# Column look-ups of a graph kernel's segment stages: four matmuls of 32 weight columns in place of two of 64

## The edit

`cols` gets a parameter `runs`, the number of matmuls into which the 128 weight columns of a tile and plane are cut. The edge stages keep two of 64 columns; the segment stages ask for four of 32, each into its own 32 partitions. The first two read the moving columns of the first half's column block, the last two those of the second half's. What is computed, the order of the groups and all waits stay.

```diff
-            def cols(t, g, first=False):
+            def cols(t, g, first=False, runs=2):
...
                 for i, k in enumerate(GROUPS[g]):
                     if k >= MT:
                         continue
+                    w = P // runs
                     for pl in range(NPL):
-                        for half in range(2):
-                            at = (pl * NB + 2 * k + half) * C
-                            mm = pe.matmul(bank[half * S:(half + 1) * S, i * C:(i + 1) * C],
-                                           oct_[:, k * P + half * S:k * P + (half + 1) * S], tab[:, at:at + C],
-                                           start=(i == 0 and pl == 0), stop=True, skip_group_check=True)
+                        for j in range(runs):
+                            lo = j * w
+                            at = (pl * NB + 2 * k + lo // S) * C
+                            mm = pe.matmul(bank[lo:lo + w, i * C:(i + 1) * C], oct_[:, k * P + lo:k * P + lo + w],
+                                           tab[:, at:at + C], start=(i == 0 and pl == 0), stop=True, skip_group_check=True)
                 return mm
...
-                        cols(t, g).then_inc(z_ps, 1)
+                        cols(t, g, runs=4).then_inc(z_ps, 1)
```

## The computation

```python
for l in range(3):                                   # L0: features x, row = src, col = dst
    f1 = relu(x[row] @ nb_W[l] + nb_b[l])
    f2 = relu(x[col] @ self_W[l] + self_b[l])
    h = relu(concatenate([f1, f2], axis=1) @ att1_W[l] + att1_b[l])
    mask = clip(sigmoid((h @ att2_W[l] + att2_b[l])[:, 0]) * (ZETA - GAMMA) + GAMMA, 0.0, 1.0)
    rowsum = segment_sum(mask, row, n) + 1e-06
    d_inv_sqrt = clip(rowsum ** (-0.5), 0.0, 10.0)
    vals = mask * d_inv_sqrt[row] * d_inv_sqrt[col]
    x = segment_sum(vals[:, None] * x[col], row, n)  # segment stage
    out = out + x
x = layernorm(x0 + out)
...
w = deg_inv_sqrt[row] * deg_inv_sqrt[col]            # L1
h = segment_sum(features[col] * w[:, None], row, n) @ weight + bias   # segment stage
x = layernorm(x + relu(h))
```

## Baseline

| | before |
|---|---|
| median of 3 runs | 9884.43 us (9882.12 to 9893.85) |
| profiled execution | 9872.45 us, span 9870.7 us |
| mean granted TensorE clock | 0.927 |
| TensorE matmuls busy | 8067.9 us (82%), 306,604 matmuls |
| TensorE weight loads busy | 7571.3 us (77%) |
| VectorE busy | 7946.9 us (81%) |
| ScalarE busy | 3112.4 us (32%) |
| GpSimd busy | 3648.6 us (37%) |
| L1040, all look-ups | 201,684 matmuls, 3979.6 us busy |
| L1149, scatters | 39,200 matmuls, 2148.9 us busy |

### Profiler output for the unedited kernel

How to read it: one execution, slowest core, us unless ns; L and a number is a source line. 1 busy time by engine, 2 the same in 40 slices (tenths; PEclk the granted TensorE clock), 3 DMA queues, 4 the chain that set the end, 5 groups by cost and what they waited for, 6 DMA issues and landing times. The chain is left out here.

```text
span 9870.7 us, 755429 instructions
## 1 busy us (share of the span) xinstructions
PE 8067.9 (82%) x306604; PEld 7571.3 (77%) x306604; DVE 7946.9 (81%) x13926; ACT 3112.4 (32%) x6110; POOL 3648.6 (37%) x4194
## 2 busy tenths in 40 slices
PE   0112278888887999899997999999998899959996
PEld 0112168888886999799997999889998899959995
DVE  9998488888887888777777888777777788878885
ACT  0010056666664444300001444310001344424441
POOL 0001700000003777500001888610000688847772
PEclk9755589999998999999998999999999999979996
DMA  1000267777765555466665555466766555545552
GB/s 28 0 0 16 49 200 224 228 226 225 228 225 156 169 169 168 133 205 210 211 210 170 170 169 171 140 188 210 210 209 184 163 170 169 168 112 168 168 168 69
DMA packets 983352, 1593.44 MB, mean 161 GB/s; under 512 B 249462, under 2 KB 732602, under 8 KB 982878
## 3 DMA queue, kind: packets, MB, share of 16 engines
q1 hardware_dynamic: 954104, 1563.61, 53.4%
q0 software_dynamic: 29152, 28.55, 1.3%
HBM read 1308.71 MB, written 283.01 MB: 161 GB/s over the span
## 5 line engine op out<-in xcount | busy, mean ns | idle before, releaser
L1040 PE MATMUL bank<-tab,extra 128*64 128x64 bf16 x201684 | 3979.6, 197 | 400.4 <-DMA extra<-one_hots 229.4
L1040 PEld LDWEIGHTS bank<-tab,extra 128*64 128x64 fp8e4 x201684 | 3724.9, 112 | 578.1 <-issue 515.8
L746 POOL TENSOR_TENSOR planes<-planes 128x448 f32<-128x448 f32 (+1 forms) x2744 | 2596.3, 949 | 727.1 <-DVE planes L1804 633.7
L1149 PE MATMUL bank<-planes,extra 128*64 128x192 bf16 x39200 | 2148.9, 248 | 68.6 <-POOL planes L746 37.5
L895 ACT CAST bank<-planes 128x448 f32<-128x448 bf16 (+1 forms) x2744 | 1471.9, 545 | 2032.9 <-DVE planes L1797 2032.7
L1804 DVE TENSOR_TENSOR planes<-planes,bank 128x448 f32<-128x448 f32 (+1 forms) x2744 | 1706.5, 622 | 220.5 <-ACT bank L895 220.1
L1797 DVE TENSOR_TENSOR planes<-bank,mask_all 128x448 f32<-128x448 f32 (+2 forms) x2744 | 1664.8, 618 | 197.2 <-PE bank L1040 85.4
L1149 PEld LDWEIGHTS bank<-planes,extra 128*64 128x64 fp8e4 x39200 | 1693.9, 108 | 144.3 <-issue 89.1
L1677 DVE SCALAR_TENSOR_TENSOR extra<-bank,a2w 128x448 f32<-128x448 f32 (+1 forms) x2058 | 1281.7, 631 | 545.7 <-PE bank L1065 507.9
L676 POOL DMA_INDIRECT xg<-q_table,ixb x294 | 278.2, 946 | 3829.8 <-ACT ixb L844 3826.5
L1065 PE MATMUL bank<-plb,extra 128*128 128x64 bf16 x44100 | 1571.0, 194 | 13.9 <-ACT plb L876 9.5
(11 more groups left out here) (245 smaller groups left out, 4352.4 us busy)
## 6 DMA issues: line engine op xcount, KB each, us to landing
extra<-one_hots SPq DMA_DIRECT2D x1372, 352.0 KB, 3.2
extra<-one_hots SPq DMA_DIRECT2D x2156, 224.0 KB, 3.1
extra<-one_hots SPq DMA_DIRECT2D x588, 208.0 KB, 2.5
one_hots<-extra SPq DMA_DIRECT2D x490, 224.0 KB, 2.4
one_hots<-extra SPq DMA_DIRECT2D x294, 352.0 KB, 3.9
work<-slot_rows_cols SPq DMA_DIRECT2D x196, 352.0 KB, 5.0
work<-slot_rows_cols SPq DMA_DIRECT2D x294, 224.0 KB, 4.1
work<-slot_rows_cols SPq DMA_DIRECT2D x98, 208.0 KB
```

The costliest lines, as they stand in the source:

```text
L746: nc.gpsimd.tensor_tensor(tiles(yrl[:, 2, a * C:b * C]), tiles(yrl[:, 1, a * C:b * C]), upper[:, 1, a:b, :], ALU.subtract).then_inc(low_re ...
L1040: mm = pe.matmul(bank[half * S:(half + 1) * S, i * C:(i + 1) * C], oct_[:, k * P + half * S:k * P + (half + 1) * S], tab[:, at:at + C], st ...
L1149: mm = pe.matmul(sum_bank[lo:lo + S, 0:NPL * C], orr[:, k * P + lo:k * P + lo + S], upper[:, :, k, :], start=(k == 0), stop=(k == TT - 1))
```

## Measured

Change in run time: +7.8%.

| | before | after |
|---|---|---|
| median | 9878.69 us (8 runs) | 10651.53 us (10645.29 to 10655.6, 8 runs) |
| ratio | | 1.078, 95% interval 1.0769 to 1.0792 |
| span of the profiled execution | 9870.7 us | 10648.3 us |
| mean granted TensorE clock | 0.927 | 0.929 |
| matmuls of the look-ups | 201,684 | 316,932 (+115,248 = 392 x 294) |

A forecast was written before the change was run, and what follows sets the result against it. TensorE, with its hand-overs, was taken to bound the segment stages; 147 x 4.9 ns = 0.72 us more a block, about 0.55 exposed, times 392 blocks gives +216 us: 10,100 us, within 9,800 to 11,300 us.

The forecast's parts named there:

- What sets the pace: Segment stages, 392 blocks of 9.87 us: TensorE with its hand-overs sets the pace, with about 1 us of slack a block.
- The direction, slower: Whole kernel: slower at chance 0.65, against same 0.15 and faster 0.20; +216 us forecast.
- The step that failed: Look-ups of a tile and plane: 2.4 ns for each matmul, four take 36.3 ns for 31.4, 0.72 us more a block.
- The dear form: Look-up matmuls: were 15.7 ns a floor between matmuls, each block gains 4.6 us, time near 11,700 us.
- The strongest way to the other side: Look-ups: independent column groups hide each other's start, about 29 ns, 0.35 us less a block, about 9,750 us; faster 0.20.
- The slack: Segment-stage block: about 0.55 of the 0.72 us more is exposed, the rest falls into slack.
- the loads' own time: Weight loads: 128 columns fit in 26.4 ns (50 row sums in 1.32 us), so 32 columns should not bind.

## Review

### Why the prediction was wrong

The main cause. Four look-up matmuls of 32 weight columns run as fast as TensorE's sequencer (whose rows show when waits and register operations are handled) issues them, so that its lead over the engine is gone at the end of each group, and the register operation and the wait that stand ahead of the next group, which used to be hidden, stop the engine for 0.18 us or more. In the kernel before the sequencer had dealt with the register operation 296 ns before the group's last look-up started, in the changed one 23 ns before it. A further wait on a semaphore that had long been set, put at four of these places, cost 46 us in the kernel before and 221 us in the changed one; that is the test that tells this cause from a cost of the width or of late data: at each of the four the changed kernel's scatter came some 105 ns later, and where the kernel before hides the same wait, the scatter came 14 ns later. The second, smaller cause is the change of width: from scatters of 64 columns to look-ups of 32 the engine takes 176 ns where it takes some 53 with one width.

Seam by seam, a block of the first segment stage grew by 1.83 us (9.84 to 11.67). Five changes from wide to narrow are 0.61 us of it. Seams in which the sequencer's rows show the lead spent are 1.35 us: 1.08 behind five of the seven groups of look-ups, 0.17 between groups 3 and 4, 0.10 ahead of group 0. Rare pauses inside groups of look-ups are about 0.08. Against this the kernel before waited 0.38 us behind group 5's look-ups for data from GpSimd, and the changed one has 0.18 there, 0.20 less. So about a third of the loss is the changes of width (392 x 0.61 = 240 us) and most of the rest the lost lead. With the scatters cut into 32 columns too, so that no width changes in the stage, the kernel took 10516.45 us beside 9888.0 for the kernel before: 628 us of the loss stay without any change of width. It gave back only some 140 us, as with its 100 further matmuls a block the distances within groups of look-ups and ahead of group 0 grew by 0.19 us.

The profiles show it: in the changed kernel, on TensorE, the time ahead of the scatters is ended by "issue", and the weight loads thin out while no other engine is busier.

```profile
L1040 PEld LDWEIGHTS bank<-tab,extra 128*64 128x64 fp8e4 x201684 | 3724.9, 112 | 578.1 <-issue 515.8
...
L1150 PEld LDWEIGHTS bank<-planes,extra 128*64 128x64 fp8e4 x39200 | 1693.4, 108 | 373.8 <-issue 269.7
...
L1042 PEld LDWEIGHTS bank<-tab,extra 128*32 128x32 fp8e4 (+1 forms) x316932 | 3608.5, 99 | 994.2 <-issue 746.6
```

The first line is the kernel before: the idle time ahead of the look-ups' weight loads was 578.1 us, 515.8 of it ended by "issue"; in the changed kernel it is 994.2 and 746.6.

Point by point:

- What sets the pace. The prediction took TensorE, with little slack, as the bound of the segment stages. That was right: what was added to TensorE's stream came out in the time, less what it took off the wait for GpSimd's data behind group 5.
- The direction, slower, was right. The size was wrong by a factor of 3.6: +216 us forecast, +773 measured.
- The step that failed: four matmuls were to take 36.3 ns in place of 31.4, from a fixed 2.4 ns for each matmul, 0.72 us for a block. That term is 0.02 us: 294 look-ups take 4.59 us a block before, 588 take 4.61 after. The four column groups do run side by side, and what stood over the stream of 26.7 ns was no cost for each matmul. In a group of 84 the starts are about 7.4 ns apart in its first half and 8.3 ns in the second. That queued instructions feed the first and the sequencer sets the pace of the second is read into this from the lead, 296 ns at the end of a wide group and 23 ns at the end of a narrow one; no row shows the queue.
- The term that was missing: the seams between groups. The prediction priced the stretches of equal matmuls and left the steps between them as they were. They hold nearly the whole loss, 1.80 of 1.83 us in a block: look-up to scatter 0.80 to 1.61 us a block, scatter to look-up 0.51 to 1.22, the step between two groups of look-ups 0.27 more.
- The dear form, that matmuls never come closer than 15.7 ns, for which 11,700 us was worked out, did not come: they come 7.9 ns apart.
- The strongest way to the other side, column groups that hide each other's start, was half right: the matmuls did overlap more, twice as many in the same time. But the work for a tile and plane stayed at 31 ns, so nothing was gained to pay for the seams.
- The slack: 0.17 of 0.72 us of new work was to fall into slack. There was some, and it can be named: the 0.38 us that a block of the kernel before waits for GpSimd's data behind group 5's look-ups. With narrow look-ups in groups 3 and 4 alone all of it was used up, and a block grew by 0.19 us for 0.55 us of new gaps; with them in groups 1 and 5 alone 0.28 us came out of 0.42. With all seven narrow 0.20 us of it were used, as this seam needs 0.18 us for the sequencer anyway.

What the profile before could have told. Its edge stages change width all the time, and the price stands there:

```profile
start us, us, engine line op out<-in xcount [idle before <-releaser]
...
2515.24 0.85 PE L1040 MATMUL bank<-tab,extra 128*64 128x64 bf16 x42
2516.02 0.79 PE L1065 MATMUL bank<-plb,extra 128*128 128x64 bf16 x21
```

42 look-ups take 0.78 us to the start of matmuls of 128 columns; the same 42 take 0.66 us to a scatter of 64. That 0.12 us is the change of width, and it says what the scatters gain by being cut in two though both halves read the same data: with one matmul of 128 columns a scatter took about the same, 85 ns for a tile in place of 86, and the kernel 10,089 us (one run). The prediction read the seam into the weight load instead, when it took the 1.32 us from 50 row sums of 128 columns to the look-ups behind them as the loads' own time. The Trainium skill, TensorEngine Tiling (Array Packing), Key Properties, says that a change of tiling mode drains TensorE; these traces agree, with 128 ns from look-ups of 64 columns to scatters of 128 and 176 ns from scatters of 64 to look-ups of 32, where with one width of 64 the same seams have about 0 and 53 ns. From look-ups of 32 to scatters of 64 no price shows, as the seam takes 181 to 182 ns with one width of 32 too. The lost lead could be seen ahead only from the trace's sequencer rows, where 296 ns of lead stand against some 204 ns from the register operation to the next group's first matmul.

### What to carry to other kernels

Cutting a matmul into more, narrower ones in separate column groups doesn't slow the array (two of 64 or four of 32 columns take 31 ns), but it also buys nothing where both halves already overlap, and each instruction takes from the sequencer's lead. Price a change in TensorE's stream at the seams too: count the steps between groups in the loop, and for each the register operations and waits (some 100 ns each here), which are free only while the queued matmuls outlast them. And keep one width of weights through a stage whose groups alternate; a change cost about 0.1 us each time here, where nothing else held the seam. Before counting a gap in full, look which waits for other engines it will shorten: one wait for GpSimd's data took up 0.20 us of the block here.

### What the runs showed of the hardware

- TensorE's sequencer issued a matmul with its weight load every 8.3 ns where its lead was spent (the second half of a group of 84); a satisfied wait took it about 105 ns, a register operation about 97.
- Its lead over the engine at the end of a group of look-ups was 295 to 297 ns wherever matmuls of 64 columns ran, 18 or 19 of them. With a spacing of 8.3 ns it was 22 to 23 ns.
- A scatter or look-up behind a satisfied wait started 106 to 108 ns after the wait's row on the sequencer wherever that row came late enough to hold it, in all eight kernels.
- Start-to-start distances of about 7.4 ns occur between matmuls of different column groups. The Trainium skill, TensorE: Matmul & The Clock Gate, Wait — 56ns, not 53.3ns?, gives a floor of about 25 ns start to start however small the matmul; across column groups this trace doesn't show it, while one column group of the narrow look-ups gets its next matmul after 33 ns in the median and 29 ns in the closest hundredth, which doesn't contradict it.
- Some pauses of 0.1 to 0.3 us inside groups of narrow look-ups, fewer than one a block in the changed kernel, stayed without a cause; no run tells whether they lie with instruction supply.
